# Setup of a fused graph, attention and mixture-of-experts kernel: queues of the first images, place of a branch, order of fold, counts and pixel copies

**Profile.** One profiled execution on the slowest core, in us unless ns is written; L12 is line 12 of the kernel. 1 busy time (PEld: TensorE's weight loads), 2 busy tenths in 40 slices (PEclk: granted clock), 3 DMA queues, 4 the chain that ended last, 5 costly groups with the idle time before them and its releaser, 6 DMA issues. The chain is left out here.

```text
span 831.6 us, 17569 instructions
## 1 busy us (share of the span) xinstructions
PE 722.3 (87%) x6794; PEld 532.3 (64%) x6794; DVE 543.8 (65%) x905; ACT 455.6 (55%) x794; POOL 404.4 (49%) x309
## 2 busy tenths in 40 slices
PE   5686774999999999999999989999999979877995
PEld 3585663676667766776577657766677656544663
DVE  6335246547875778568956886578847885776555
ACT  1134435446755576556854595467645645555572
POOL 2000211356546555566545754665555546745663
PEclk9699697899999999999999999999999999979898
DMA  5836250676257633763188417762423242323550
GB/s 79 133 40 89 32 87 1 132 109 149 60 121 119 143 86 85 127 144 94 46 151 144 109 45 141 104 161 60 117 73 80 82 95 74 103 61 77 142 152 21
DMA packets 54979, 80.45 MB, mean 97 GB/s; under 512 B 25874, under 2 KB 38058, under 8 KB 54506
## 3 DMA queue, kind: packets, MB, share of 16 engines
q1 hardware_dynamic: 54050, 77.22, 44.4%
q10 hardware_dynamic: 840, 2.01, 1.4%
HBM read 65.39 MB, written 4.18 MB: 84 GB/s over the span
## 5 line engine op out<-in xcount | busy, mean ns | idle before, releaser
L1007 ACT ACTIVATE shared<-expert_ps,b1s 128x408 f32<-128x408 f32 x512 | 286.2, 599 | 156.9 <-PE expert_ps L841 153.0
L1411 POOL TENSOR_TENSOR shared<-shared 128x408 f32<-128x408 f32 x221 | 256.9, 1163 | 214.3 <-DVE shared L1343 203.4
L841 PE MATMUL expert_ps<-shared 128*64 128x408 f16 x2048 | 244.0, 346 | 19.3 <-ACT shared L1007 18.0
L871 PE MATMUL expert_ps<-shared,w2s 128*64 128x204 f32 x2048 | 224.9, 342 | 6.8 <-DVE shared L1343 5.7
L1343 DVE SCALAR_TENSOR_TENSOR shared<-expert_ps,b2p,shared 128x408 f32<-128x408 f32 x256 | 160.3, 637 | 74.4 <-PE expert_ps L871 35.8
L871 PEld LDWEIGHTS expert_ps<-shared,w2s 128*64 128x64 f32 x2048 | 144.2, 139 | 55.1 <-DVE shared L1343 15.9
L1395 POOL TENSOR_TENSOR st<-st,mhalf 102x16 f32<-102x16 f32 x24 | 76.2, 3174 | 176.7 <-DVE st L1179 176.7
L841 PEld LDWEIGHTS expert_ps<-shared 128*64 128x64 f16 x2048 | 95.7, 110 | 99.8 <-ACT shared L1007 57.2
L737 PE MATMUL front<-adj,shared 112*128 112x168 f32 (+2 forms) x384 | 56.7, 302 | 8.3 <-ACT shared L959 7.4
L737 PEld LDWEIGHTS front<-adj,shared 112*128 112x128 f32 x384 | 52.8, 194 | 15.3 <-issue 15.3
L935 ACT COPY px<-xt 96x448 f32<-96x448 f32 (+1 forms) x64 | 55.8, 907 | 4.9 <-DMA xt<-xt 4.9
(11 more groups left out here) (189 smaller groups left out, 807.5 us busy)
## 6 DMA issues: line engine op xcount, KB each, us to landing
shared<-gates_d SPq DMA_DIRECT2D x256, 204.0 KB, 4.1
xt<-in_x SPq DMA_DIRECT2D x45, 196.0 KB
xt<-xt SPq DMA_DIRECT2D x7, 1175.2 KB, 9.7
out<-alone SPq DMA_DIRECT2D x16, 204.0 KB
xt<-xt ACTq DMA_DIRECT2D x1, 1175.2 KB, 10.8
gates_d<-shared SPq DMA_DIRECT2D x8, 102.0 KB, 2.3
xt<-in_x ACTq DMA_DIRECT2D x3, 196.0 KB
shared<-in_L_ffn_w SPq DMA_DIRECT2D x1, 512.0 KB, 6.3
```

What stands on the lines that cost most here:

```text
L841: m = mm(Z[r, n % 2, 0:GROUP], w1s[:, part, e, r], x2T[:, par, g // 2, GROUP * (g % 2):GROUP * (g % 2 + 1)], start=(part == 0), stop=(part ...
L871: m = mm(O[D * e:D * (e + 1), turn % 2, r], w2s[:, 2 * ep + e, :], hid[:, (n - 1 + e) % 4, r], start=True, stop=True)
L1007: act.activation(hid[:, n % 4, :], Z[:, n % 2, 0:GROUP], ACT.Relu, bias=b1s[:, n % EXPERTS:n % EXPERTS + 1]).then_inc(sems["hidden"], 1)
L1411: tt(acc[:, g % 2], acc[:, g % 2], tmp[:, (7 * g + ep) % TMPS], ALU.add).then_inc(sems["added"], 1)
```

**Timings so far.**

- time, median of 3: 829.11 us (827.55 to 831.81)
- profiled execution, its own time: 833.39 us
- span of the profiled execution: 831.6 us
- TensorE matmul busy: 722.3 us (87%)
- VectorE busy: 543.8 us (65%)
- ScalarE busy: 455.6 us (55%)
- GpSimd busy: 404.4 us (49%)
- DMA: 80.45 MB, mean 97 GB/s

**Reference program.**

```python
p = x.reshape(B, 3, 28, 8, 28, 8).transpose(0, 2, 4, 1, 3, 5).reshape(B, 784, 192)
h = p @ W_embed + b_embed + sin_positional_encoding(784, 64)[None]
deg = zeros(784).at[dst].add(1.0) + 1.0
dinv = deg ** (-0.5)
for i in range(3):
    hw = h @ W_gcn[i]
    agg = (hw / deg).at[:, dst].add(hw[:, src] * dinv[src] * dinv[dst])
    h = relu(agg + b_gcn[i])
h = h @ W_out + b_out
h = concatenate([h, txt], axis=1)
h = h + attention(layernorm(h))
h = h + experts(layernorm(h))        # 16 experts, gates of the top 2
```

**Patch.** Images 0 and 1 (the first pair, `p` 0) are loaded in three parts from ScalarE's queue and three from GpSimd's, and the second pair in three from SyncE's and three from GpSimd's. The copy inside SBUF is issued in two parts, each with a semaphore of its own, for all pairs. The loads of the experts' weights wait for the first pair's second part. TensorE's fold and near counts stand ahead of the branch, whose body now holds the far counts alone and adds them over the near ones. ScalarE gathers the first pair's pixels before it copies the spread roots (`dinv`). Slots move for the third pair's pixels and for `w1_turn`.

```diff
-    (("pixels", "act", 0, 45), ("pixels", "act", 1, 47), ("pixels", "act", 2, 59), ("pixels", "act", 3, 62),
-     ("pixels", "act", 4, 62), ("pixels", "act", 5, 62), ("pixels", "act", 6, 63), ("pixels", "act", 7, 63),),
+    (("pixels", "act", 0, 45), ("pixels", "act", 1, 47), ("pixels", "act", 2, 47), ("pixels", "act", 3, 47),
+     ("pixels", "act", 4, 47), ("pixels", "act", 5, 47), ("pixels", "act", 6, 47), ("pixels", "act", 7, 47),),
...
-    (("gate_parts", "dve", 0, 40), ("w1_turn", "pe", 0, 43), ("w1_max", "dve", 0, 50),
+    (("gate_parts", "dve", 0, 40), ("w1_turn", "pe", 0, 57), ("w1_max", "dve", 0, 50),
...
+        def image_loaded(q, p):
+
+            if isinstance(p, int) and p < 2:
+                q.wait_ge(s_xpool, 16 * CH * (p + 1))
+                q.wait_ge(sems["x_in"], 16 * CH * (p + 1))
+            else:
+                after(q, "x_in", p, 0)
+
         def shift_image(q, p):
 
             n = GRID * GRID * PATCH
-            after(q, "x_in", p + 1, 0)
+            image_loaded(q, p)
             flat_x = xt[:].rearrange("p i w -> p (i w)")
-            q.dma_start(flat_x[KE // 2:KE, 0:n - RUN], flat_x[0:KE // 2, RUN:n]).then_inc(sems["x_shift"], 16)
+            for h, (n0, n1) in enumerate(((0, HALF_ROWS), (HALF_ROWS, n - RUN))):
+                q.dma_start(flat_x[KE // 2:KE, n0:n1], flat_x[0:KE // 2, n0 + RUN:n1 + RUN]
+                            ).then_inc(sems[f"x_shift_{h}"], 16)
...
-            for part in range(3):
-                load_image_part(sp, 0, part)
...
+            after(sp, "x_shift_1", 1, 0)
             sp.dma_start(w1n[:], w1.rearrange("e h f -> h e f")).then_inc(s_wx, 16)
...
-                parts = iter(range(2 * CH) if ahead is not None and not last else ())
+                parts = iter(range(2 * CH if ahead else CH) if ahead is not None and not last else ())
...
-            def fold_embedding():
-                pe.wait_ge(s_wemb, 16 * 9)
...
+            pe.wait_ge(s_wemb, 16 * 9)
...
+            for j in range(EC):
+                if j == EC // 2:
+                    spread_roots()
+                pe.wait_ge(s_src, j + 1)
+                for t in range(NB - 1):
+                    m = count(near_count(t), t, j, *window(t), first=t % 3 == 0)
+            m.then_inc(s_cnt, NB - 1)
+            pe.wait_ge(s_posx, 2)
+            for j in range(EC):
+                m = count(near_count(NB - 1), NB - 1, j, *window(NB - 1))
+            m.then_inc(s_cnt, 1)
+
             pe.wait_ge(s_far, 1)
             far_pe = pe.value_load(far[0:1, 0:1], min_val=0, max_val=1)
             with pe.If(far_pe):
-                fold_embedding()
-                spread_roots()
-                pe.wait_ge(s_src, EC)
-                pe.wait_ge(s_posx, 2)
                 for q in range(2 * NB):
...
-            with pe.Else():
-                fold_embedding()
...
-            for part in range(3, 6):
+            for part in range(CH):
                 load_image_part(act, 0, part)
...
+            for k in range(2 * RUN):
+                pixels(0, k)
             act.wait_ge(s_dinv_ps, 1)
             act.copy(dinv[:, 0:4 * TB], F[0:TB, 2, 0:4 * TB]).then_inc(s_dinv, 1)
             act.copy(dinv[:, 4 * TB:], F[0:TB, 3, 0:3 * TB]).then_inc(s_dinv, 1)
-            for k in range(2 * RUN):
-                pixels(0, k)
...
             pool.memset(ones16[:], 1.0).then_inc(s_oned, 1)
+            pool.memset(ones[:], 1.0).then_inc(s_oned, 1)
...
-            pool.memset(ones[:], 1.0).then_inc(s_oned, 1)
+            for part in range(CH, 2 * CH):
+                load_image_part(pool, 0, part, s_xpool)
...
+            after(pool, "pixels", 0, 2 * RUN)
+            for part in range(CH, 2 * CH):
+                load_image_part(pool, 1, part, s_xpool)
```

More of the change, by code:

```diff
@@ L52 @@
 UNADDED = 3
+HALF_ROWS = 16 * GRID * PATCH
 TURNS = tuple(t for u in range(UNITS)
@@ L388, in build @@
         s_fold2 = sem("fold_matrix_set")
+        s_xpool = sem("image_parts_by_pool")
         counts = {
-            "x_in": 96, "x_shift": 16, "pixels": 2 * RUN, "txt_in": 32, "embedded": 2, "mixed": 4, "nodes": 6,
+            "x_in": 96, "x_shift_0": 16, "x_shift_1": 16, "pixels": 2 * RUN, "txt_in": 32, "embedded": 2, "mixed": 4, "nodes": 6,
             "aggregated": 6, "graph": 6, "tokens_ps": 2, "tokens": 3, "stat": 7, "centred": 2, "squared": 3,
@@ L431, in bank16, with load_image_part @@
             return F[:, i, :].bitcast(F16)
-        def load_image_part(q, p, part):
+        def load_image_part(q, p, part, landed=None):
             b, c = part // CH, part % CH
@@ L437, in load_image_part @@
             r = PATCH * part
-            q.dma_start(xt[r:r + PATCH], src[c]).then_inc(sems["x_in"], 16)
+            q.dma_start(xt[r:r + PATCH], src[c]).then_inc(landed or sems["x_in"], 16)
+        def image_loaded(q, p):
[4 more added lines that the diff above has]
+                after(q, "x_in", p, 0)
         def shift_image(q, p):
             n = GRID * GRID * PATCH
-            after(q, "x_in", p + 1, 0)
+            image_loaded(q, p)
             flat_x = xt[:].rearrange("p i w -> p (i w)")
-            q.dma_start(flat_x[KE // 2:KE, 0:n - RUN], flat_x[0:KE // 2, RUN:n]).then_inc(sems["x_shift"], 16)
+            for h, (n0, n1) in enumerate(((0, HALF_ROWS), (HALF_ROWS, n - RUN))):
+                q.dma_start(flat_x[KE // 2:KE, n0:n1], flat_x[0:KE // 2, n0 + RUN:n1 + RUN]
+                            ).then_inc(sems[f"x_shift_{h}"], 16)
         block = ctx.enter_context(nc.Block())
@@ L625, in _ @@
             m.then_inc(s_degs, 1)
-            def fold_embedding():
-                pe.wait_ge(s_wemb, 16 * 9)
[L629 to L640, removed]
+            pe.wait_ge(s_wemb, 16 * 9)
+            for w in range(RUN):
+                t = tr(F[:, 0, KE * w:KE * (w + 1)], wemb[:, w, :], ident[0:KE, 0:KE])
+            t.then_inc(s_fold_ps, 1)
+            pe.wait_ge(s_posb, 1)
+            for t in range(NB):
+                m = mm(O[0:TB, 0, D * t:D * (t + 1)], pos[:, TB * t:TB * (t + 1)], wg[0:D, 0, 0:D], start=True, stop=True)
+            m.then_inc(s_posx_ps, 1)
+            pe.wait_ge(s_fold, 1)
+            pe.wait_ge(s_reach, 3)
+            for w in range(RUN):
+                m = mm(F[0:KE, 1, 128 * w:128 * (w + 1)], wembT[:, w, :], wg[:, 0, :], start=True, stop=True)
+            m.then_inc(s_fold_ps, 1)
             def spread_roots():
@@ L929, in pixels @@
                 if k == 0:
-                    after(act, "x_in", p + 1, 0)
-                    after(act, "x_shift", p + 1, 0)
+                    image_loaded(act, p)
+                if k % RUN == 0:
+                    after(act, f"x_shift_{k // RUN}", p + 1, 0)
                 if w == 0:
@@ L1069, in _ @@
                 for q in range(2 * NB):
-                    dve.wait_ge(s_cnt, q + 1)
+                    dve.wait_ge(s_cnt, NB + q + 1)
                     weigh(T[0:TB, q % 4, 0:HALF], q // 2, HALF * (q % 2), HALF * (q % 2 + 1), 1)
```

**Forecast.** The first pair's serial chain up to the experts was taken as the bound; an embedding starting near 45 us rather than 48.6 and under 1.5 us from third-pair pixels were summed to 4 to 6 us: 824 us, between 817.5 and 830.5.

**Outcome.** The kernel now needs 1.3% more time.

The changed kernel takes 843.63 us (median of 3, 839.41 to 846.77) against 829.11 us: slower by 1.3%, a ratio of 1.0134 with a 95% interval of 1.0087 to 1.0181, so small but clear of the noise. The profiled execution of the changed kernel took 839.41 us, its span is 837.6 us (831.6 before).

The account below looks back on a forecast made before the run.

Parts of the forecast that it names:

- The idle time of 11.8 us ahead of the fold: TensorE before its fold at 28.70 us: 11.8 us without releaser, read as the jump over the far-edge body fetching its target.
- weights, fold, counts and pixels would come early: Ahead of the first embedding: weights at 19 to 21 us, fold ending 25 to 27, counts 37 to 39, first pixels 33 to 36.
- the embedding would start near 45 us: First pair: embedding starts near 45 us rather than 48.6, after the branch between counts and embedding, estimated at 5 to 8 us.
- the price of the jump: Branch moved between counts and first embedding: estimated at 5 to 8 us.
- Its own terms: Gain: embedding starting near 45 us rather than 48.6 (3.6 us), plus under 1.5 us from the third pair's pixels; stated sum 4 to 6.
- the loads of the experts' weights and images would meet the jump: Between counts and embedding: the branch stands there while the expert weights load; the jump estimated at 5 to 8 us.
- the third queue for images would delay the embedding's weights: At the start: images on a third queue compete with the embedding's weights, which land at 19 to 21 us, against 18.47 before.
- pixels of the third pair would fill a wait of ScalarE: They fill ScalarE's 6.79 us wait for TensorE and free it before the first expert step: under 1.5 us gained.
- time saved early reaches the end almost undiminished: Serial chain of the first pair up to the first expert work: engines mostly wait, so early savings should reach the end.
- The way to a slower kernel that was named: Branch takes 11.8 us on the path, weights held to 23, counts end 41, embedding starts 53: 833 us; chance of slower 0.11.

**Why the prediction was wrong.**

The prediction was 824 us; the changed kernel took 843.63 us, and 841.98 us in a second measurement. The main cause is a jump. TensorE's branch skips the counts of far edges, a body of 336 counting matmuls and some more. The change moved that branch from ahead of the fold (the product of the embedding's weights and the first graph layer's) to between the edge counts and the first embedding. There its cost rose from one gap of 11.8 us, of which some 10.2 us came after the weights had landed, to two gaps of 8.39 and 4.56 us (5.58 and 5.56 us in a second profile) and an embedding at a lower clock (10.4 us instead of 6.3). With the body cut to one matmul per output, so that the branch stays but the jump is short, the kernel took 827.04 us, 14.9 us less; between the last count and the embedding's end it then took 6.3 us instead of 21.3, a difference of 15.0 us. That is all of the slowdown.

Point by point:

- The idle time of 11.8 us ahead of the fold was read as the jump over the far body, waiting for its target to be fetched. That was right. In the changed kernel with the branch put back ahead of the fold, a gap of 9.13 us stood there and the two at the embedding were gone; with the body left out (828.25 us) or cut short (827.04 us) no such gap was left. In each of these gaps the instruction queue brought a block, and in the gap of 11.8 us TensorE went on 1.6 us after it had come in. The Trainium skill (Runtime: NRT & Kernel Launch, Instruction fetch mechanics) says that a taken branch whose target lies outside the fetched window forces a fetch of the target's block before the engine goes on. By that rule the gap stands wherever the jump stands, and the traces agree: 11.8 us ahead of the fold, 8.39 us ahead of the embedding, none for the short jump.
- That weights, fold, counts and pixels would come early was right. The weights landed at 19.0 us (forecast 19 to 21; 21.9 in the second profile), the last count ended at 37.6 us (37 to 39; 42.3), the pixels (ScalarE's copies, which the embedding multiplies) began at 32.94 us (33 to 36).
- That the embedding would start near 45 us, behind a jump of 5 to 8 us, was nearly right: the gap ahead of it was 8.39 us and it started at 45.98 us, still 3.2 us ahead of the kernel before (49.16). No row was given for the 5 to 8 us.
- The step that failed is the price of the jump. Its term held one gap, and from the embedding's start the prediction went straight to a gain of 4 to 6 us, as if the embedding would run as before. (Its own terms, 3.6 us and up to 1.5, make 3.6 to 5.1.) Before, the embedding ended 6.3 us after its start; now 14.9 us. Of these 8.6 us, 4.56 are the second gap after six matmuls, and 4.1 are matmuls at the lower clock: the granted clock was 0.50 and 0.63 behind the gaps, 1.00 in the kernel before. With the first gap, the jump so cost 17.0 us between the last count and the embedding's end (15.0 in the second profile), and not 5 to 8. Ahead of the fold the same jump had been followed by no visible second gap. The lower clock could have been seen there: the fold's first four matmuls took 0.90 us behind the gap of 11.8 us, and 0.55 us in the changed kernel, behind one of 1.59.
- That the loads of the experts' weights and images would meet the jump was seen, but was priced at nothing beyond the 5 to 8 us. With those loads held back until the embedding's end, the gaps shrank from 8.39 and 4.56 us to 3.48 and 2.32 us, so about half of them goes with the loads; that the fetch queues behind data fits this, but was not tested by itself. That kernel took 850.87 us all the same, because the experts' weights then came too late and TensorE waited 13.03 us for them.
- That the third queue for images would delay the embedding's weights was right in direction: with it they landed at 19.0 to 22.7 us in six profiles, without it at 18.5 and 18.8 us.
- That pixels of the third pair would fill a wait of ScalarE was right (the wait fell from 6.79 to 2.20 us), but worth nothing: from the exponential of the gates to the copy of the gates it was 3.99 us before (143.48 to 147.47) and 3.98 us after (147.20 to 151.18).
- That time saved early reaches the end almost undiminished, the premise of the prediction, is not borne out. In the profile with the short body the embedding began 7.6 us earlier than in the kernel before (41.59 against 49.16) and the first gates were copied 7.8 us earlier (139.68 against 147.47), but by the medians that kernel was only 4.0 us faster, and the interval of its ratio (0.9946 to 1.0013) doesn't exclude that it was no faster at all. Why stays open.
- The way to a slower kernel that was named, a jump of 11.8 us wholly on the path with late weights and an embedding that starts at 53 us, 833 us, had the right kind of cause, but the embedding started at 45.98 us (47.92 in the second profile); it lacked the second gap and the clock.

With TensorE's order put back and all other parts kept, the kernel took 830.79 us against 831.06 us: in that order queues, split copy, ScalarE's order and slots make no difference that can be measured. With the new order alone in the old kernel it took 834.84 us against 830.91 us, a ratio of 1.0094 (1.0049 to 1.0138), so the order costs by itself, and the whole change (841.98 us) costs more. That loads which the other parts bring to the time of the jump make this difference fits the second gap, 1.16 us at a DMA share of 0.24 with the order alone against 5.56 us at 0.87 in the changed kernel, but no run tests it by itself.

A few microseconds can't be followed through single profiles to the end. From the copy of the first gates to the end the eight profiles took between 684.1 us (the kernel before) and 691.1 us (the body left out), and TensorE's busy time for the same 6064 matmuls lay between 626.3 and 632.1 us. The changed kernel's two profiles, 686.4 and 686.3 us, and that with the short body, 686.7 us, lie close together, so the difference between these arises ahead of the experts. The profile of the kernel before belongs to an execution 4.3 us above its median, and the first of the changed kernel to one 4.2 us below its own, so the delay of 3.71 us to that copy understates the loss.

**What to carry to other kernels.**

A branch over a long body can cost its jump even when the body never runs, so look in the idle time for gaps that wait for nothing and stand where a branch stands: here they were the price of the jump, and moving the work around it only moved them. Before such a jump is put on a path, shorten the body that it skips, or place it where the engine waits anyway and little data moves. Here, in the changed kernel, cutting the body was worth 14.9 us and putting the jump back ahead of the fold 11.2 us (841.98 - 830.79). And price what stands behind a gap at the clock and the instruction supply that it will find there, not by its old duration: the embedding took 6.3 us before, 14.9 us behind the jump.

**What the runs showed of the hardware that was not expected.**

- One far jump starved TensorE twice: 8.39 us at its target and 4.56 us six matmuls later, each with one 0.02 MB block on the instruction queue. Both were shorter with the loads held back: 3.48 and 2.32 us with DMA shares of 0.02 and 0.03, against 1.20 and 0.88.
- A short taken jump showed no gap: the embedding's first matmul began at 41.59 us, behind the last count's end at 41.55. The Trainium skill (Advanced Engine Details and Errata, Control Flow Timing) gives about 108 ns for a compare-and-branch; the trace, with 0.04 us, agrees that a near branch is small, and shows that a far one is not.
- After gaps of 8.39 and 4.56 us the granted clock stood at 0.50, the 1.2 GHz level, and was 0.63 on average over the 8.9 us of matmuls that followed.
